# Cross attention: both score calls of a pair of heads issued together, and PSUM banks of jobs and transposed weights given out by the expected end of their reads

**Profiler page.** One profiled execution on the slowest core, in us unless ns is written; L12 is line 12 of the kernel. 1 busy time (PEld: TensorE's weight loads), 2 busy tenths in 40 slices (PEclk: granted clock), 3 DMA queues, 4 the chain that ended last, 5 costly groups with the idle time before them and its releaser, 6 DMA issues.

```text
span 1592.5 us, 27670 instructions
## 1 busy us (share of the span) xinstructions
PE 1387.5 (87%) x9268; PEld 1120.1 (70%) x9268; DVE 1103.5 (69%) x2434; ACT 935.7 (59%) x2307; POOL 822.9 (52%) x862
## 2 busy tenths in 40 slices
PE   4778999999999999857999999679898969988891
PEld 3556777777777777645999999345555549987781
DVE  4777766666666766556788874788989944665535
ACT  4666565655655655442788851467777724466663
POOL 3664554444444444433788851486868740155550
PEclk8899999999999999956999999899999987998896
DMA  4100000000000000047466567634343401244584
GB/s 145 41 28 7 28 8 8 2 8 8 2 8 2 8 1 1 1 167 283 146 233 227 203 232 265 249 134 139 121 136 124 146 24 57 94 159 159 178 262 175
DMA packets 52942, 167.85 MB, mean 105 GB/s; under 512 B 13178, under 2 KB 22340, under 8 KB 44996
## 3 DMA queue, kind: packets, MB, share of 16 engines
q1 hardware_dynamic: 45316, 145.63, 25.9%
q0 software_dynamic: 7488, 20.46, 4.0%
HBM read 149.28 MB, written 16.78 MB: 104 GB/s over the span
## 4 chain that ended last, share of the span: by engine, by line
PE 34%; DVE 8%; issue 5%; POOL 5%; ACT 4%; DMA 2%; POOLq 0%; DVEq 0%; SPq 0%; ACTq 0%
PE m_ps L1713 10%; PE m_ps L1736 10%; POOL s_hc L2010 3%; DVE s_h L2337 2%; PE s_yps L2410 2%; PE m_ps L1710 2%; PE m_ps L1731 2%; PE m_ps L1693 1%; PE m_ps L1633 1%; ACT s_dps L2081 1%; PE s_jps L2444 1%; PE m_ps L1643 1%; DVE s_inp L2231 1%; DVE tokens L1600 1%; PE m_ps L1661 1%
## 5 line engine op out<-in xcount | busy, mean ns | idle before, releaser
L306 POOL TENSOR_TENSOR a_pexp<-a_pexp,a_rsum 128x384 f32<-128x384 f32 (+1 forms) x320 | 246.4, 788 | 301.7 <-DVE a_rsum L523 301.7
L396 ACT ACTIVATE a_pexp<-a_ps,a_nmax 128x384 f32<-128x384 f32 (+1 forms) x320 | 181.2, 566 | 171.4 <-DVE a_nmax L519 170.8
L1713 PE MATMUL m_ps<-m_xT,m_w1s 128*128 128x256 f32 x1344 | 211.9, 297 | 23.1 <-issue 20.8
L1713 PEld LDWEIGHTS m_ps<-m_xT,m_w1s 128*128 128x128 f32 x1344 | 186.5, 202 | 26.8 <-issue 23.4
L1736 PE MATMUL m_ps<-m_w2s,m_hs 128*128 128x256 f32 x1344 | 203.6, 289 | 1.2 <-DVE m_hs L1532 1.1
L519 DVE TENSOR_REDUCE a_nmax<-a_ps 128x1 f32<-128x384 f32 (+1 forms) x320 | 154.1, 524 | 70.3 <-PE a_ps L620 69.3
L1736 PEld LDWEIGHTS m_ps<-m_w2s,m_hs 128*128 128x128 f32 x1344 | 182.4, 197 | 2.0 <-issue 1.3
L2010 POOL TENSOR_TENSOR s_hc<-s_h,s_bc_rows 128x1024 f32<-128x1024 f32 x64 | 151.1, 2364 | 59.3 <-DVE s_h L2337 57.8
L1096 POOL DMA_INDIRECT m_xrow<-table,m_row_from x78 | 80.1, 1027 | 143.3 <-DVE m_row_from L1431 107.2
L2337 DVE TENSOR_TENSOR_SCAN s_h<-s_dps,s_inp 128x512 f32<-128x512 f32 x128 | 149.2, 1210 | 0.0
L636 PE MATMUL a_ps<-a_ident,a_pexp 128*128 128x128 f32 x896 | 144.3, 273 | 3.4 <-ACT a_pT L255 3.0
(11 more groups left out here) (402 smaller groups left out, 3433.2 us busy)
## 6 DMA issues: line engine op xcount, KB each, us to landing
s_bc_rows<-s_bc_table SPq DMA_DIRECT2D x64, 512.0 KB, 3.7
arrived<-in_down SPq DMA_DIRECT2D x29, 1024.0 KB, 6.3
arrived<-in_up SPq DMA_DIRECT2D x23, 1024.0 KB
m_w<-in_up SPq DMA_DIRECT2D x24, 512.0 KB
m_w<-in_down SPq DMA_DIRECT2D x24, 512.0 KB
arrived<-results SPq DMA_DIRECT2D x3, 1024.0 KB, 8.7
m_fin<-results SPq DMA_DIRECT2D x4, 768.0 KB
tokens<-in_x SPq DMA_DIRECT2D x8, 256.0 KB, 6.7
```

Source lines behind the costliest of these rows:

```text
L306: nc.gpsimd.tensor_tensor(pexp[:, r, 0:n], pexp[:, r, 0:n], rsum[:, r:r + 1].to_broadcast([128, n]), ALU.mult).then_inc(normed, 1)
L396: nc.scalar.activation(pexp[:, r, 0:n], ps_s[score_bank(u)][:, 0:n], ACT.Exp, bias=nmax[:, r:r + 1], accum_out=sums[:, r:r + 1]).then_inc( ...
L1713: last = nc.tensor.matmul(ps_hid[ft % RING], w1s[wb][wp][:, k, of], xT[:, j % 2, xp, k, :], start=(k == 0 and wp == 0 and xp == 0), stop=( ...
```

**Timings so far.**

| | us |
|---|---|
| median of three runs | 1597.16 |
| the profiled execution, its own time | 1594.27 |
| its span in the profile | 1592.5 |
| PE busy, whole span | 1387.5 (87%) |
| DVE, ACT, POOL busy, whole span | 1103.5, 935.7, 822.9 |
| stretch 400 to 450 us (cross attention): PE busy | 49.13 of 50.00 |
| the same stretch: DVE, ACT, POOL busy | 31.94, 29.70, 22.22 |

**Reference program.**

```python
def _L0_xattn_ref(queries, keys, values, wq_w, wq_b, wk_w, wk_b, wv_w, wv_b, mk, mv, wo_w, wo_b):
    H, DK, DV = (16, 64, 64)
    MEM = 128
    ...
    q = (queries @ wq_w + wq_b).reshape(B, S, H, DK).transpose(0, 2, 1, 3)
    k_proj = keys @ wk_w + wk_b
    v_proj = values @ wv_w + wv_b
    k_ext = jnp.concatenate([k_proj, jnp.broadcast_to(mk, (B, MEM, H * DK))], axis=1)
    v_ext = jnp.concatenate([v_proj, jnp.broadcast_to(mv, (B, MEM, H * DV))], axis=1)
    ...
    scores = jnp.einsum('bhsd,bhtd->bhst', q, k) / jnp.sqrt(jnp.float32(DK))
    attn = jax.nn.softmax(scores, axis=-1)
    out = jnp.einsum('bhst,bhtd->bhsd', attn, v)
    out = out.transpose(0, 2, 1, 3).reshape(B, S, H * DV)
    return out @ wo_w + wo_b
```

**Patch.** In cross attention the score calls of step `v` and of step `v + 2` are both issued at the start of step `v` for every fourth `v` (`scores_at`); a score call there waits for the exponential of the unit three before it. The scores of cross attention have four banks (0 to 3). The remaining four (4 to 7) are shared by the jobs, the transposed weights and the products with the values; each time the bank is taken whose content should be read first, by an estimate in steps (`read_by`: 1.4 steps for weights, 2.1 for products with values, 1.8 for jobs). Self attention keeps three score banks and has one bank each for the transposed weights and for the products with values, with the numbers of the two swapped. PSUM is declared as one tensor of eight banks.

```diff
-        ps = [ctx.enter_context(nc.psum_tensor(f"a_ps{n}", [128, 512], fp32)) for n in range(8)]
-        ps_s, PT_BANK, LAST_PT_BANK = ps[0:3], 3, 4
+        ps_all = ctx.enter_context(nc.psum_tensor("a_ps", [128, 8, 512], fp32))
+        ps = [ps_all[:, n, :] for n in range(8)]
+        SELF_PT_BANK, SELF_PV_BANK = 4, 3
...
-        score_bank = lambda u: u % 3
+        score_bank = lambda u: u % 3 if u < NS else u % 4
...
-        pt_bank = lambda n: ps[PT_BANK if n < NS // 2 else PT_BANK + n % 2]
...
+        def scores_at(v):
+
+            return (v,) if 0 <= v < NS and v % 2 == 0 else (v, v + 2) if NS <= v < UNITS and v % 4 == 0 else ()
...
-            for kind, b, part, parts in JOBS_AT.get(v, []) + ([("pv", m, 0, 1)] if m is not None else []):
+            u = pt_at(v)
+            POOLED = (4, 5, 6, 7) if v >= NS + T_LAG else (5, 6, 7)
+            for kind, b, part, parts in JOBS_AT.get(v, []) + ([("pt", u, 0, 1)] if u is not None else []) + ([("pv", m, 0, 1)] if m is not None else []):
                 if part == 0:
-                    if kind in FIXED and v <= SHARED_TO:
+                    if kind == "pt" and u < NS:
+                        bank = SELF_PT_BANK
+                    elif kind in FIXED and v <= SHARED_TO:
                         bank = FIXED[kind]
...
-                        bank = min((5, 6, 7), key=lambda n: (busy_to.get(n, FIRST) >= v, order[n]))
+                        bank = min(POOLED, key=lambda n: (read_by.get(n, FIRST), order[n]))
...
-                    busy_to[bank] = v + parts - 1
+                    read_by[bank] = v + parts - 1 + {"pt": 1.4, "pv": 2.1}.get(kind, 1.8)
...
                 def scores(u):
...
-                    if u >= 2:
-                        pe.wait_ge(exped, u - 1)
+                    if u < NS:
+                        if u >= 2:
+                            pe.wait_ge(exped, u - 1)
+                    else:
+                        pe.wait_ge(exped, max(u - 2, NS))
+                        if u == NS + 2:
+                            pe.wait_ge(o_split, LAST_IN_SELF_PV_BANK + 1)
...
                 def transpose_weights(u):
                     n = pt_of(u)
                     pe.wait_ge(normed, u + 1)
-                    if 1 <= n <= NS // 2:
-                        pe.wait_ge(pt_copied[(n - 1) % 2], (n - 1) // 2 + 1)
-                    elif n == NS // 2 + 1:
-                        pe.wait_ge(o_split, LAST_IN_PT_BANK + 1)
-                    elif n >= 2:
-                        pe.wait_ge(pt_copied[n % 2], n // 2)
+                    if BEFORE["pt", u] is not None:
+                        wait_drained(pe, BEFORE["pt", u])
...
                 for v in range(FIRST, END):
...
-                    if v % 2 == 0 and 0 <= v < UNITS:
-                        scores(v)
+                    for u in scores_at(v):
+                        scores(u)
                     for job in JOBS_AT.get(v, []):
                         run_job(*job)
```

More of the change, by code:

```diff
@@ L111, in attention_layers @@
         by_nd = lambda a: a.rearrange("p (t d) -> p t d", t=ND)
-        score_bank = lambda u: u % 3
+        score_bank = lambda u: u % 3 if u < NS else u % 4
         pt_of = lambda u: u // 2 if u < NS else NS // 2 + u - NS
         pts_of_pair = lambda m: 2 * m + 2 if m < SELF_PAIRS else NS // 2 + 4 * m + 4 - NS
-        pt_bank = lambda n: ps[PT_BANK if n < NS // 2 else PT_BANK + n % 2]
         keys_of = lambda u: S if u < NS else KEYS
+        assert NS % 4 == 0
+        def scores_at(v):
+            return (v,) if 0 <= v < NS and v % 2 == 0 else (v, v + 2) if NS <= v < UNITS and v % 4 == 0 else ()
         def pt_at(v):
@@ L157, in attention_layers @@
         NUMBER, BANK, BEFORE, HIGH, DONE_AT = {}, {}, {}, {}, {}
-        FIXED = {"qk0": 6, "qkT0": 6, "qk1": 7, "qkT1": 7, "xnT": 5, "vs": 5, "oself": 5, "pv": LAST_PT_BANK}
+        FIXED = {"qk0": 6, "qkT0": 6, "qk1": 7, "qkT1": 7, "xnT": 5, "vs": 5, "oself": 5, "pv": SELF_PV_BANK}
         WITH_HIGH = ("xnT", "qkT0", "qkT1", "ctxT", "x1T") + tuple(f"k{p}" for p in range(PX)) + tuple(f"q{p}" for p in range(PX))
-        last_in, order, busy_to = {}, {5: -3, 6: -2, 7: -1}, {}
+        last_in, order, read_by = {}, {4: -4, 5: -3, 6: -2, 7: -1}, {}
         HELD_TO, SHARED_TO = NS - 10, NS - 8
@@ L175, in attention_layers @@
                     order[bank] = len(BANK)
-                    busy_to[bank] = v + parts - 1
-                if part == parts - 1 and kind != "pv":
+                    read_by[bank] = v + parts - 1 + {"pt": 1.4, "pv": 2.1}.get(kind, 1.8)
+                if part == parts - 1 and kind not in ("pt", "pv"):
                     NUMBER[kind, b] = len(NUMBER)
@@ L181, in attention_layers @@
                         HIGH[kind, b] = len(HIGH)
-        LAST_IN_PT_BANK = max(b for kind, b in BANK if kind == "pv" and BANK[kind, b] == LAST_PT_BANK)
+        LAST_IN_SELF_PV_BANK = max(b for kind, b in BANK if kind == "pv" and BANK[kind, b] == SELF_PV_BANK)
         CHUNKS = [("wo0", 0, 2)] + [("wk", c, 5 + 3 * c) for c in range(4)] + [("mk", c, 16 + 2 * c) for c in range(2)] \
@@ L223, in wait_drained @@
                 eng.wait_ge(o_split, b + 1)
+            elif kind == "pt":
+                eng.wait_ge(pt_copied[pt_of(b) % 2], pt_of(b) // 2 + 1)
             elif kind == "xnT":
@@ L254, in copy_pt @@
             if u < NS:
-                copy(pT[:, m % 2, :, 0:ND, tok(s)], pt_bank(n)[:].rearrange("p (h k s) -> p h k s", h=2, k=ND)).then_inc(pt_copied[n % 2], 1)
+                copy(pT[:, m % 2, :, 0:ND, tok(s)], ps[BANK["pt", u]].rearrange("p (h k s) -> p h k s", h=2, k=ND)).then_inc(pt_copied[n % 2], 1)
             else:
-                copy(pT[:, m % 2, u % 2, :, tok(s)], pt_bank(n)[:, 0:KEYS].rearrange("p (k s) -> p k s", k=KX)).then_inc(pt_copied[n % 2], 1)
+                copy(pT[:, m % 2, u % 2, :, tok(s)], ps[BANK["pt", u]][:, 0:KEYS].rearrange("p (k s) -> p k s", k=KX)).then_inc(pt_copied[n % 2], 1)
         with nc.Block() as block:
@@ L395, in exponentials @@
                         act.wait_ge(pt_raw, pt_of(u - RING) + 1)
-                    nc.scalar.activation(pexp[:, r, 0:n], ps_s[score_bank(u)][:, 0:n], ACT.Exp, bias=nmax[:, r:r + 1],
+                    nc.scalar.activation(pexp[:, r, 0:n], ps[score_bank(u)][:, 0:n], ACT.Exp, bias=nmax[:, r:r + 1],
                                          accum_out=sums[:, r:r + 1]).then_inc(exped, 1)
@@ L518, in _ @@
                             dve.wait_ge(scores_raw, u + 1)
-                            nc.vector.tensor_reduce(nmax[:, u % RING:u % RING + 1], ps_s[score_bank(u)][:, 0:keys_of(u)], AX.X, ALU.max, negate=True).then_inc(maxed, 1)
+                            nc.vector.tensor_reduce(nmax[:, u % RING:u % RING + 1], ps[score_bank(u)][:, 0:keys_of(u)], AX.X, ALU.max, negate=True).then_inc(maxed, 1)
                     u = v - R_LAG
@@ L619, in scores @@
                             of = slice(64 * h, 64 * h + 64)
-                            last = nc.tensor.matmul(ps_s[score_bank(u + h)][:, 0:n], q[a][of, tok(s)], k[b][of, :], start=(a == 0 and b == 0), stop=(b == 1))
+                            last = nc.tensor.matmul(ps[score_bank(u + h)][:, 0:n], q[a][of, tok(s)], k[b][of, :], start=(a == 0 and b == 0), stop=(b == 1))
                             if b == 1:
@@ L635, in transpose_weights @@
                         for k in range(keys_of(u) // 128):
-                            last = nc.tensor.transpose(pt_bank(n)[:, at + k * 128:at + k * 128 + 128], pexp[:, g % RING, k * 128:k * 128 + 128], ident[:])
+                            last = nc.tensor.transpose(ps[BANK["pt", u]][:, at + k * 128:at + k * 128 + 128], pexp[:, g % RING, k * 128:k * 128 + 128], ident[:])
                     last.then_inc(pt_raw, 1)
```

**Forecast.** The prediction took PE to bound cross attention: 25.6 us saved by joining, less 8.4 us in dense groups and 3 us of other bank waits, leaves 14 us, so 1583 us, with a range of 1571 to 1596 us.

**Effect.** Slower: a run takes 1.1% more time than it did.

The changed kernel takes 1613.79 us in the median of 10 runs (1607.28 to 1617.9), the kernel before 1594.53 us in as many (1590.91 to 1599.84). The ratio is 1.0111, with a 95% interval of 1.0093 to 1.013: slower by about 18 us (the two medians by themselves lie 19.3 us apart). The profiled execution took 1605.74 us, with a span of 1604.0 us.

The account below looks back on a forecast made before the run.

Parts of the forecast that it names:

- PE bounds cross attention: In cross attention PE is busy 49.13 of 50 us and hardly waits, so only shortening PE's own sequence can pay.
- Joining saves 0.40 us for each four units: Cross attention's score calls: one entry and one exit fewer per joined pair, 0.18 + 0.12 + 0.10 us; 64 joined calls, 25.6 us at most.
- Bank waits take 3 us in all: Cross attention: PE's other waits for undrained banks, outside the loss in dense groups, take about 3 us off the saving.
- the steps with many key and query jobs keep 8.4 us of the saving: Cross attention where q and k jobs are dense: about 28 of 64 groups lose 0.3 us of 0.4 each, 8.4 us.
- the strongest way to the other side: Four shared banks make PE wait 0.6 us in each of 64 groups, 38 us, ending near 1610 us; slower by over 0.5%: 0.10.

**Why the prediction was wrong.**

The prediction was 1583 us, faster by 14 us (from 1597.16 us, the median of three runs), with a range of 1571 to 1596 us and a chance of 0.10 for slower by over 0.5%. Measured: 1613.79 us, slower by about 18 us against the 1594.53 us of ten runs. The main cause of the outcome: the joined score calls need a fourth score bank, which leaves four shared banks instead of five for jobs, transposed weights and products, and in PE's list a bank now comes up for writing again before ScalarE or VectorE has got round to reading it. With the calls kept apart, giving out five shared banks by the new rule took 1589.31 us and four took 1607.88 us; with joined calls, and the scores of one unit in four left out to make room ("unscored" below), five took 1575.62 us and four 1610.52 us.

**PE bounds cross attention.** Right for the kernel before: busy for 49.13 of 50 us, with 8.4 us of waits in 450 us. But it did not follow that a shorter list for PE shortens the time. The other engines had room on average (ACT was busy for 29.70 us of the 50), yet the chain from maximum through exponential and high part to the copy was only just in time for it: VectorE had to wait for scores at only 53 of some 118 score calls in those 450 us, and at the others it came later than PE. Full on PE and just in time behind it are no contradiction, and an average share tells nothing of the second.

**Joining saves 0.40 us for each four units, 25.6 us in all, in PE's own list.** Right. By the mean distances between starts in the timeline, 210 to 570 us, a score call up to the next job took 0.723 us before, and the way from transposes to scores 0.430 us; now the pair takes 1.252 us, and transposes to a job cost 0.24 us where nothing waits. That is 2 x 0.723 + 0.430 - 1.252 - 0.24 = 0.38 us. The Trainium skill ("TensorEngine Tiling (Array Packing)", section "Key Properties") says that a change of the tiling mode drains TensorE. The trace agrees that each change costs time: a visit to the 64-row products costs 0.18 us on the way in, 0.12 us after the first product and 0.10 us on the way out. The changed kernel makes one such visit where it made two.

**Bank waits take 3 us in all, and the steps with many key and query jobs keep 8.4 us of the saving (0.3 us in each of 28 groups of four units): this step failed.** From the first score call of cross attention to that of its last four units it took 478.9 us before and 494.2 us after, 15.3 us more for 63 groups, 0.24 us for each. With the 0.38 us saved, waits and delays grew by 0.62 us for each group, 39 us over the 64, where 11.4 us were allowed. That is the size that the prediction named as the strongest way to the other side, at 0.6 us, 38 us and 1610 us, and thought unlikely. It should have weighed more, for the reuse of the banks could be counted from the diff. The old layout gave the weights two banks and everything else three; over the last seven sequences, working through the new rule gives 428 times that a bank is written anew, and 95 of them come one step after its last content was written. In the old layout it was 25 times, all over the content of a job, as the weights came back to their two banks every second step; with five banks under the new rule it is 18. Of the 95, 32 are products that take the bank of the weights of the step before. One step is about 1 us of job and transposes, and a copy that stands behind maximum and exponential is not done by then: in one stretch of the trace after, weights transposed from 412.58 us on were copied by 415.36 us, and the product that gets their bank started at 415.61 us, after a wait of 0.79 us.

Where the loss lies was foreseen better than its size. This is the mean time of each of the eight groups of four units in a sequence, over the six middle sequences, from the first score product of a group to that of the next, in us. Groups 1, 5, 6 and 8 are dense, with three or four key and query jobs each; the others have one at most:

| group | 1 | 2 | 3 | 4 | 5 | 6 | 7 | 8 |
|---|---|---|---|---|---|---|---|---|
| before | 7.45 | 7.46 | 8.19 | 7.40 | 8.99 | 7.45 | 7.41 | 7.45 |
| changed | 8.64 | 7.06 | 7.43 | 6.99 | 9.53 | 8.63 | 7.42 | 8.58 |
| new rule, five banks, calls apart | 7.46 | 7.46 | 7.44 | 7.39 | 8.84 | 7.46 | 7.40 | 7.45 |
| new rule, four banks, calls apart | 8.34 | 7.46 | 7.45 | 7.39 | 9.17 | 8.35 | 7.40 | 8.05 |
| five banks, calls apart, one unit in four unscored | 7.46 | 7.44 | 7.46 | 7.39 | 8.83 | 7.45 | 7.39 | 7.43 |
| five banks, calls joined, one unit in four unscored | 7.66 | 7.11 | 7.06 | 6.99 | 9.18 | 7.07 | 7.05 | 7.04 |

In the four dense groups the changed kernel did not keep 0.1 us of the saving, as predicted, but lost 0.5 to 1.2 us each. Groups 2 and 4 kept all 0.4 us. With the calls apart, the fourth bank in place of the fifth costs 0.3 to 0.9 us in each dense group and nothing in the others.

**The parts do not add up.** The new rule with five banks and separate calls gained 6.4 us (1589.31 against 1595.68 us for the kernel before, measured beside it); the table shows where, in group 3 above all, as a wait of the old layout is gone. Four banks for five cost 18.6 us with separate calls (1607.88 us), but 34.9 us with joined calls; and joining gained 11.0 us with five banks (1575.62 against 1586.66 us) but lost about 3 us with four (448.9 against 445.7 us over seven of the eight sequences). The sum -6.4 - 11.0 + 34.9 = 17.5 us comes close to the measured 18 us, though its terms 11.0 and 34.9 are from kernels with one unit in four unscored. The prediction took the saving first and the waits as a small deduction from it; but joining also makes the waits longer. The likely reason, which no run tests by itself: where a score call stood between two steps, PE went from the transposes to the next job in 0.430 + 0.723 = 1.15 us, and now it does so in 0.24 us, while the reader of the bank comes no sooner.

**Dense steps keep part of the saving back.** With five banks the size was about right and the place only half: joining lost 0.20 and 0.35 us in groups 1 and 5 and gained 0.33 to 0.40 us in the other six, the dense groups 6 and 8 among them. In all 11 of the 25 us arrived, and PE waited for 11.4 us in 450 us against 4.3 us with separate calls.

With the copy of the weights cut to a third and the calls apart, having four banks in place of five cost 5.5 us and not 18.6 us (1589.45 against 1583.99 us): most of the price is in how late the copies end, be it for their own length or for the work on ScalarE and VectorE ahead of them. The Trainium skill ("Perfetto Trace Analysis", section "Optimization Strategy") says that consistent bubbles on the engine that should be saturated can mean too little SBUF or PSUM for the next tile. The trace agrees: in the changed kernel PE's products with the values waited 35 times in 450 us, 0.6 us on average, and 7 times with a fifth bank and one unit in four unscored.

What stays open: whether room for the weights can be had in the unused 128 columns at the end of the score banks. A kernel that puts every second set there was written and has no time: in it PE would write a bank while VectorE reads it, with nothing to order the two. The Trainium skill ("PSUM — Partial Sum Buffer", section "PSUM bank collisions raise a hardware error") says that two engines on one bank and the same partitions at the same time raise an error and that the bank is to be guarded by a semaphore; no run here shows it. Open as well: whether four banks given out in another way would do better (the older split, weights on two and the rest on two, took 1635.8 us with joined calls), and whether a sixth bank would bring the saving that five still leave out.

**What to carry to other kernels.**

Before an engine's list is made shorter, take for each buffer it writes the distance in steps to the next write of the same buffer, and set the time of that distance against the time in which the last reader, with all that stands ahead of it on its engine, is done; here 95 rewrites after one step, where there had been 25, turned 25 us of saving into 18 us of loss. Where a reordering costs a buffer, test the loss of the buffer alone first: with the order left as it was, four banks in place of five cost 18.6 us. The rule that gives out banks by the expected end of their reads was worth having by itself, with all five banks: 6 us.

**What the runs showed of the hardware that was not expected.**

Going from 128-row products to 64-row ones and back costs TensorE 0.38 us for each visit of two heads (the way in 0.42 us where transposes to a 128-row product take 0.24 us; the first step inside 0.28 us and the way out 0.27 us where products inside follow every 0.17 us), three quarters as much as the three pairs of products themselves (3 x 0.17 us); it appears nowhere as a wait, only in the distance between starts. And PE's busy share hid it: at 98% busy, its list still had 25 us that could be taken out.
